# Normalisations and spectral mixing of three batches moved from the tail of a transformer block into slots of the attention streams, on one Trainium2 core

## Chip, core and metric
The kernel runs on one core of a Trainium2 chip. The metric is the device time of one execution in microseconds; less is better. An execution's time is some 2 us more than its span, which the profile counts from the first instruction to the last.

## What is computed
Four batches of 1024 tokens with 128 channels go through attention (16 heads of 64, a bias that depends on the distance of two tokens) and a spectral feed-forward part. Both stand between two normalisations and a residual sum.

```python
x = x + layernorm(attention(layernorm(x)))      # softmax(q k^T / 8 + bias[h]) v, then @ Wo + bo
x = x + layernorm(ffn(layernorm(x)))            # real(ifft(fft(x) @ w)) + bias: one real 128x128 matrix M
```

The part on attention runs for each (batch, head). Everything behind it (three normalisations per batch, two sums, one product with M) is small, and token by token: a batch needs nothing of another.

## The kernel before
**Streams.** The five engines have written-out orders. Strings such as `POOL_ORDER` give one period of an engine's work, letter by letter; `turns` (L106) repeats a string for 39 periods, and an index that lies outside a letter's range is left out. One period is one pair of heads of one batch: 8 pairs by 4 batches are 32 pairs, so periods 0 to 7 are batch 0, 8 to 15 batch 1, and so on. What the letters are: `1` scores for the row maximum (L636), `2` scores for the softmax (L654), `V` the product with v (L669 to L671), `R` row maximum (L839), `N` near bias (L851), `E` exponential (L742), `H` its high half in f16 (L759), `L` its low half on POOL (L809), `q`, `v` projections, `m` maxima turned (L680, copied out by DVE's L870 once per head), `t` the output turned (L715), `y` its product with Wo (L724), added up by DVE in `ys` (L903). A period has 16 tiles of 128x1024 scores. All engines read the next instruction only when the one before has been issued, so the strings decide who waits behind whom.

**One buffer for small products.** `aux`, one PSUM bank, is used by q, v, t, y, m, x in turn; `AUX` numbers the turns, and each waits until the one before it is free.

**Jobs.** The first normalisation of batches 1 to 3 runs in six slots (a slot is a period): `JOBS` names a batch and a half of it (512 tokens) per slot. In slot s the job's statistics are taken on DVE (`s`, `dve_norm`, L913 to L916); ACT then makes a guess of 1/sqrt by Ln and Exp (`n`, `act_norm`, L795, L797), and POOL refines it by seven small operations (`a`, `pool_scale`, L818 to L829). In slot s+1 ACT's `n` scales the tokens (L790), and in s+2 PE turns them (`x`, `pe_tokens`, L735), ACT and DVE copy them out as `xh` and `xl`.

**Tail.** When the last `y` is summed up, the streams end and the tail begins: `ROUNDS` orders twelve normalisations (kind k = 0 of the attention's result, 1 of the first sum, 2 of the mixed result; four batches each) of 1024 tokens. For each, DVE takes statistics (L493, L497, L500), ACT a root (L522), DVE the reciprocal (L503) and the shift (L516), ACT scales (L528) or, for k = 1, DVE (L510). POOL adds (L544, L548), PE turns and mixes (L557, L564, L565), ACT copies (L537), SP writes the result (L571). The tokens x are read again into the memory of PP, which is free by then.

Of the kernel before, what the change touches and what calls it, by code (L numbers as in the profile page):

```python
# [23 lines left out]
ACT = mybir.ActivationFunctionType  # L24
# [32 lines left out]
SP_ORDER = 'TTWQKmm'  # L57
SP_FIRST = {'T': 2, 'W': 1, 'Q': 1, 'K': 1, 'm': 1}
# [69 lines left out]
def build(nc, x, wq, wkv, wo, bo, rel, wr, wi, fbias, onehot, steps, block_mask, dft, low, out):  # L128
    ctx = ExitStack()
    with ctx:  # L130
# [278 lines left out]
        def dve_first(dve):  # L409
# [38 lines left out]
            for which in range(2):  # L448
# [15 lines left out]
        ROUNDS = [[(0, 0)], [(0, 1)], [(0, 2), (1, 0)], [(0, 3), (1, 1)], [(1, 2), (2, 0)], [(1, 3), (2, 1)],  # L464
                  [(2, 2)], [(2, 3)]]
        order = [norm for norms in ROUNDS for norm in norms]
        scaled_order = [norm for norm in order if norm[0] != 1]
        x1 = Pf[:, 0:BLOCKS * D].rearrange("p (g d) -> p g d", d=D)
        xn1 = [Pf[:, 8192 + 1024 * i:9216 + 1024 * i] for i in range(2)]
        xt1 = [Pf[:, 10240 + 1024 * i:11264 + 1024 * i] for i in range(2)]  # L470
        x_back = sem("x_back")
        t_dve = sem("t_dve")
        var_ready, sd_back, scale_ready = sem("var_ready"), sem("sd_back"), sem("scale_ready")
        yn_ready, x1_ready, zn_ready = sem("yn_ready"), sem("x1_ready"), sem("zn_ready")
        xn1_ready, tr1_done, xt1_done, z_done = (sem(s) for s in ("xn1_ready", "tr1_done", "xt1_done", "z_done"))
        o_ready, out_done = sem("o_ready"), sem("out_done")
        outv = out.rearrange("b (t p) d -> p (b t) d", p=128)

        def in_tiles(a):
            return a.rearrange("p (g d) -> p g d", d=D)  # L480


        def dve_round(dve, norms):
            before = order.index(norms[0])
            own = (2 * NT + 1) * before
            for k, b in norms:
                if k == 1:
                    dve.wait_ge(x1_ready, b + 1)
                if k == 2:
                    dve.wait_ge(z_done, b + 1)  # L490
                src = (ys[:, of(b), :], x1[:, of(b), :], in_tiles(st[b % 2][:, :]))[k]
                for g in range(NT):
                    nc.vector.bn_stats(st6[:, b * NT + g, :], src[:, g, :]).then_inc(t_dve, 1)  # L493
# [7 lines left out]
            for k, b in norms:  # L501
# [4 lines left out]
                if k == 1:  # L506
                    if b >= 2:
                        dve.wait_ge(tr1_done, b - 1)
# [536 lines left out]
```

## Time and profile before

| what | before |
|---|---|
| median of 3 runs | 1352.23 us (1351.4 to 1352.54) |
| the profiled execution | 1351.89 us, its span 1349.8 us |
| PE busy | 1270.8 us, 94% |
| ACT busy | 1185.1 us, 88% |
| DVE busy | 1143.5 us, 85% |
| POOL busy | 1132.2 us, 84% |

The profiled execution is 0.34 us under the median. Busy shares are means over the whole span. The streams fill nearly all of it; in the last slices PE's share falls off, and there the engines take turns.

### The profile page before, as it was taken

The page shows a single profiled execution, that of the slowest core. Times are in us where ns is not written, and L with a number is a line of the kernel's source. Part 1 is how long each engine was busy: PE and PEld are TensorE (multiplying, and loading weights), DVE is VectorE, ACT ScalarE, POOL GpSimd, SP SyncE. Part 2 cuts the span into 40 slices and gives each one's busy share as a digit, 9 for nine tenths or more (in the row PEclk, how much of TensorE's full clock was granted, in tenths as well). Part 3 has the DMA queues.
Part 4 walks back from the last instruction along what each step waited for, and adds up shares of the span by engine and source line. Part 5 has one row for each costly group of instructions (what it writes and reads, how often), then busy time and mean ns, then how long its engine had stood idle before and what let it go on. Part 6 is the DMA issues. An engine that isn't in the chain of part 4 may idle for free.

```text
span 1349.8 us, 42316 instructions
## 1 busy us (share of the span) xinstructions
PE 1270.8 (94%) x17554; PEld 824.0 (61%) x17554; DVE 1143.5 (85%) x2968; ACT 1185.1 (88%) x1426; POOL 1132.2 (84%) x588
## 2 busy tenths in 40 slices
PE   4799999999999999999999999999999999999734
PEld 2256666666666666666666666666666666666634
DVE  6888999988888888888888988888898888887285
ACT  5699999999999999999999999999999999999554
POOL 8499898899888988889888988898888888898622
PEclk8899999999999999999999999999999999999867
DMA  6633222333332222333322223333322223330202
GB/s 187 184 92 91 64 69 53 89 92 91 91 90 66 73 61 78 92 91 91 91 80 73 68 55 91 92 91 91 91 70 73 66 68 91 92 91 2 65 0 63
DMA packets 66655, 109.63 MB, mean 81 GB/s; under 512 B 10944, under 2 KB 29376, under 8 KB 66464
## 3 DMA queue, kind: packets, MB, share of 16 engines
q1 hardware_dynamic: 65824, 106.08, 29.3%
q8 instruction: 138, 2.26, 0.7%
q10 hardware_dynamic: 640, 0.86, 0.3%
q14 instruction: 53, 0.43, 0.1%
HBM read 53.06 MB, written 3.24 MB: 42 GB/s over the span
## 4 chain that ended last, share of the span: by engine, by line
PE 82%; POOL 6%; ACT 4%; issue 3%; DVE 2%; SPq 2%; DMA 1%; POOLq 0%; ACTq 0%; DVEq 0%
PE st L654 20%; PE pre L654 10%; PE pv L669 10%; PE pv L671 9%; PE pv L670 8%; PE st L636 6%; PE aux L694 6%; POOL PP L809 5%; PE aux L724 4%; PE pre L636 3%; PE aux L705 2%; PE aux L715 2%; ACT P L742 1%; ACT PP L759 1%; POOL ys L548 1%
## 5 line engine op out<-in xcount | busy, mean ns | idle before, releaser
L809 POOL TENSOR_TENSOR PP<-P,PP 128x1024 f16<-128x1024 f32 x512 | 1077.2, 2137 | 152.4 <-ACT PP L759 150.5
L759 ACT ACTIVATE PP<-P 128x1024 f16<-128x1024 f32 x512 | 524.7, 1053 | 1.0
L669 PEld LDWEIGHTS pv<-V,PP 128*128 128x128 f16 x4096 | 379.6, 99 | 96.9 <-issue 64.5
L839 DVE CUSTOM_DVE_ANT_0 st<-st,toep 128x1024 f32<-128x1024 f32 x342 | 421.8, 1247 | 7.5 <-issue 6.8
L669 PE MATMUL pv<-V,PP 128*128 128x65 f16 x4096 | 420.8, 193 | 6.4 <-POOL PP L809 4.9
L670 PE MATMUL pv<-V,PP 128*128 128x64 f16 x4096 | 419.5, 193 | 0.0
L671 PE MATMUL pv<-V,PP 128*128 128x65 f16 x4096 | 418.3, 195 | 0.0
L670 PEld LDWEIGHTS pv<-V,PP 128*128 128x128 f16 x4096 | 381.5, 97 | 25.2
L671 PEld LDWEIGHTS pv<-V,PP 128*128 128x128 f16 x4096 | 381.9, 98 | 0.0
L742 ACT ACTIVATE P<-st 128x1024 f32<-128x1024 f32 x341 | 346.0, 1024 | 26.3 <-DVE st L851 21.9
L654 PE MATMUL st<-q,k 128*128 128x512 f16 x1364 | 342.1, 380 | 2.5 <-ACT P L742 1.6
L839 DVE CUSTOM_DVE_ANT_0 pre<-pre,toep 128x1024 f32<-128x1024 f32 x170 | 212.1, 1248 | 3.0 <-issue 2.9
L654 PEld LDWEIGHTS st<-q,k 128*128 128x128 f16 x1364 | 122.1, 98 | 144.0 <-ACT P L742 12.1
L851 DVE TENSOR_TENSOR st<-st,near 128x308 f32<-128x308 f32 (+1 forms) x341 | 160.0, 469 | 45.5 <-PE st L654 42.6
L742 ACT ACTIVATE P<-pre 128x1024 f32<-128x1024 f32 x171 | 175.1, 1024 | 11.2 <-DVE pre L851 8.8
L654 PE MATMUL pre<-q,k 128*128 128x512 f16 x684 | 176.0, 380 | 2.3 <-ACT P L742 1.3
L636 PE MATMUL st<-k,q 64*128 64x512 f16 x684 | 123.7, 388 | 8.3 <-DVE mcol L839 4.0
L878 DVE SCALAR_TENSOR_TENSOR loT<-aux,hiT 128x512 f16<-128x512 f32 x124 | 85.3, 688 | 31.7 <-ACT hiT L766 28.3
L654 PEld LDWEIGHTS pre<-q,k 128*128 128x128 f16 x684 | 61.1, 98 | 73.8 <-ACT P L742 7.5
L851 DVE TENSOR_TENSOR pre<-pre,near 128x308 f32<-128x308 f32 (+1 forms) x171 | 80.2, 469 | 23.8 <-PE pre L654 22.5
L766 ACT ACTIVATE hiT<-aux 128x512 f16<-128x512 f32 x124 | 73.7, 594 | 16.4 <-PE aux L694 14.6
L724 PEld LDWEIGHTS aux<-wos,OT 128*128 128x128 f32 x512 | 64.4, 191 | 16.3 <-ACT OT L780 12.0
(140 smaller groups left out, 1317.4 us busy)
## 6 DMA issues: line engine op xcount, KB each, us to landing
toep<-brow_d SPq DMA_DIRECT2D x64, 480.0 KB, 4.6
q<-hiT SPq DMA_DIRECT2D x128, 128.0 KB, 2.3
k<-hiT SPq DMA_DIRECT2D x124, 128.0 KB, 2.3
near<-erow_d SPq DMA_DIRECT2D x64, 154.0 KB, 4.3
q<-loT SPq DMA_DIRECT2D x64, 128.0 KB, 2.4
k<-loT SPq DMA_DIRECT2D x64, 128.0 KB, 2.4
k<-far_d SPq DMA_DIRECT2D x62, 64.0 KB, 2.0
out<-ys SPq DMA_DIRECT2D x4, 512.0 KB, 3.2
```

The source lines that it names most:

```text
L636: last = nc.tensor.matmul(dst[:, 512 * half:512 * half + 512], high[rows, u % 4, 128 * tile:128 * tile + 128], k1[rows, u % 4, 512 * half: ...
L654: last = nc.tensor.matmul(dst[:, 512 * half:512 * half + 512], kk[:, u % 4, 128 * tile:128 * tile + 128], qq[:, u % 4, 512 * half:512 * ha ...
L669: nc.tensor.matmul(acc, PP[:, u % 2, j, 0, part], v[:, DH:2 * DH + 1], start=(j == 0), stop=False)
L670: nc.tensor.matmul(acc[:, 0:DH], PP[:, u % 2, j, 0, part], v[:, 0:DH], start=False, stop=False)
L671: last = nc.tensor.matmul(acc, PP[:, u % 2, j, 1, part], v[:, DH:2 * DH + 1], start=False, stop=(j == NT - 1))
L724: last = nc.tensor.matmul(aux[:, 128 * g:128 * g + 128], OT[:, 128 * g:128 * g + 128], wos[:, s // 2 % PAIRS, :], start=True, stop=True)
L742: nc.scalar.activation(P32[:, a % RING, :], scores(('2', a))[:, :], ACT.Exp).then_inc(exp_done, 1)
L759: nc.scalar.activation(PP[:, u % 2, j, 0, :], P32[:, a % RING, :], ACT.Copy).then_inc(ph_done, 1)
L809: nc.gpsimd.tensor_tensor(PP[:, u % 2, j, 1, :], P32[:, a % RING, :], PP[:, u % 2, j, 0, :], ALU.subtract).then_inc(lo_done, 1)
L839: nc.vector.tensor_tensor_reduce(out=banks[:, :], in0=banks[:, :], in1=toep[:, u % 3, 128 * tile:128 * tile + N], scale=1.0, scalar=-3.0e3 ...
L851: nc.vector.tensor_tensor(banks[:, lo:hi], banks[:, lo:hi], near[:, u % 4, lo - first:hi - first], ALU.add).then_inc(near_done, 1)
L878: nc.vector.scalar_tensor_tensor(out=loT[:, which, part], in0=aux[:, :], scalar=(QSCALE, KSCALE)[which] / WSCALE, in1=hiT[:, which, part], ...
```

## The change
The jobs become of four kinds. Kind `x` is the old one (slots 0 to 5). For each of batches 0, 1, 2, once its last pair has been summed up, slots 9, 17 and 25 and those behind hold the tail's work in halves of 512 tokens: kind 0 (slots +0, +1), kind 1 (+2, +3), kind 2 (+5, +6), 18 jobs in all. They use the same letters s, n, a with the same instructions as an x job; behind kind 1, `x` turns the half (one ACT copy, no DVE part) and the new letter work of `z`, which was in the strings without a use, multiplies it by M (`pe_mix`) and adds the bias on DVE (`dve_mix`). POOL's `a` gets the residual sum of the job before (`pool_add`, 12 in all) ahead of its seven small operations. SP reads the batch's tokens again (`X`) and writes its result (`O`) at the end of periods 9, 17, 25 and 17, 25, 33. `ys` has blocks for four batches: the tokens read again and the normalised half go to blocks that are free at the time (`FRESH`, `SPARE`).

The last batch stays behind the streams, in two halves (half 1 first), with the old ways of statistics and root; its sums are DVE's now (`dve_add`), and POOL has nothing there.

```diff
-SP_ORDER = 'TTWQKmm'
-SP_FIRST = {'T': 2, 'W': 1, 'Q': 1, 'K': 1, 'm': 1}
+SP_ORDER = 'TTWQKmmOX'
+SP_FIRST = {'T': 2, 'W': 1, 'Q': 1, 'K': 1, 'm': 1, 'O': 0, 'X': 0}
 COUNT = {'1': NT * UNITS, '2': NT * UNITS, 'V': NT * UNITS, 'R': NT * UNITS, 'N': NT * UNITS, 'E': NT * UNITS,
          'H': NT * UNITS, 'L': NT * UNITS, 'G': 2 * UNITS, 'm': UNITS, 'q': 4 * ITERS, 'v': 2 * ITERS, 't': 2 * ITERS,
          'y': 2 * ITERS, 'T': UNITS, 'W': ITERS, 'Q': ITERS, 'K': ITERS}
-SLOTS = ITERS + 3
 TOKENS = 2 * (B - 1)
-JOBS = {slot: (1 + slot // 2, slot % 2) for slot in range(TOKENS)}
+ENDED = {b: PAIRS * (b + 1) + 1 for b in range(B - 1)}
+JOBS = {slot: ('x', 1 + slot // 2, slot % 2) for slot in range(TOKENS)}
+for b, slot in ENDED.items():
+    for kind, later in ((0, 0), (1, 2), (2, 5)):
+        for half in range(2):
+            JOBS[slot + later + half] = (kind, b, half)
 JOB = {slot: place for place, slot in enumerate(JOBS)}
-USED = {'s': set(JOBS), 'n': {slot + d for slot in JOBS for d in (0, 1)},
-        'x': {slot + 2 for slot in range(TOKENS)}, 'z': set(), 'a': set(JOBS)}
+ADD = {slot: place for place, slot in enumerate(slot for slot in JOBS if JOBS[slot][0] in (0, 2))}
+FED = {slot + 2 for slot in JOBS if JOBS[slot][0] in ('x', 1)}
+USED = {'s': set(JOBS), 'n': {slot + d for slot in JOBS for d in (0, 1)}, 'x': FED,
+        'z': {slot for slot in FED if slot >= PAIRS}, 'a': set(JOBS) | {slot + 1 for slot in ADD},
+        'X': set(ENDED.values()), 'O': {slot + PAIRS for slot in ENDED.values()}}
+FRESH, SPARE = (3, 3, 0), (2, 0, 1)
...
+        LAST = B - 1
+        HALVES = (1, 0)
+        TURN = {(k, half): 2 * k + place for k in range(3) for place, half in enumerate(HALVES)}
+        xt1 = {1: OT[:, :], 0: Pf[:, 0:512]}
...
-        def dve_round(dve, norms):
...
-        def act_round(act, norms):
...
-        def pool_tail(pool):
...
+        def dve_stats(dve, k, half):
+            turn = TURN[k, half]
+            groups = last_half(LAST, half)
+            if k == 0:
+                dve.wait_ge(aux_free, AUX['y', 2 * ITERS - 1 - half] + 1)
+                src = ys[:, groups, :]
+            elif k == 1:
+                dve.wait_ge(x1_ready, HALVES.index(half) + 1)
+                src = ys[:, last_half(1, half), :]
+            else:
+                dve.wait_ge(z_done, HALVES.index(half) + 1)
+                src = in_tiles(pre[:, 512 * half:512 * half + 512])
+            for g in range(4):
+                nc.vector.bn_stats(st6[:, groups.start + g, :], src[:, g, :]).then_inc(t_dve, 1)
+            dve.wait_ge(t_dve, 9 * turn + 4)
+            for g in range(groups.start, groups.stop):
+                nc.vector.bn_aggr(mv[:, g, :], st6[:, g, :]).then_inc(t_dve, 1)
+            dve.wait_ge(t_dve, 9 * turn + 8)
+            nc.vector.tensor_scalar(rs[:, groups], mv[:, groups, 1], EPS, None, ALU.add).then_inc(var_ready, 1)
+            dve.wait_ge(sd_back, turn + 1)
+            nc.vector.reciprocal(rs[:, groups], sd[:, groups]).then_inc(t_dve, 1)
+            dve.wait_ge(t_dve, 9 * turn + 9)
+            nc.vector.scalar_tensor_tensor(out=nm[:, groups], in0=mv[:, groups, 0], scalar=-1.0, in1=rs[:, groups],
+                                           op0=ALU.mult, op1=ALU.mult).then_inc(scale_ready, 1)
+        def dve_add(dve, k, half):
+            own, kept = ys[:, last_half(LAST, half), :], ys[:, last_half(1, half), :]
+            dve.wait_ge(tail_norm, TURN[k, half] + 1)
+            if k == 0:
+                dve.wait_ge(fresh_in[LAST], 16)
+                nc.vector.tensor_tensor(kept, kept, own, ALU.add).then_inc(x1_ready, 1)
+            else:
+                nc.vector.tensor_tensor(own, kept, own, ALU.add).then_inc(o_ready, 1)
+        def dve_tail(dve):
+            dve_stats(dve, 0, 1)
+            dve_stats(dve, 0, 0)
+            dve_add(dve, 0, 1)
+            dve_stats(dve, 1, 1)
+            dve_add(dve, 0, 0)
+            dve_stats(dve, 1, 0)
+            dve_stats(dve, 2, 1)
+            dve_stats(dve, 2, 0)
+            dve_add(dve, 2, 1)
+            dve_add(dve, 2, 0)
+        def act_root(act, k, half):
+            groups = last_half(LAST, half)
+            act.wait_ge(var_ready, TURN[k, half] + 1)
+            nc.scalar.activation(sd[:, groups], rs[:, groups], ACT.Sqrt).then_inc(sd_back, 1)
+        def act_scale(act, k, half):
+            groups = last_half(LAST, half)
+            act.wait_ge(scale_ready, TURN[k, half] + 1)
+            src = (ys[:, groups, :], ys[:, last_half(1, half), :], in_tiles(pre[:, 512 * half:512 * half + 512]))[k]
+            for g in range(4):
+                at = groups.start + g
+                last = nc.scalar.activation(ys[:, at, :], src[:, g, :], ACT.Identity, bias=nm[:, at:at + 1], scale=rs[:, at:at + 1])
+            last.then_inc(tail_norm, 1)
+        def act_turned(act, half):
+            act.wait_ge(tr1_done, HALVES.index(half) + 1)
+            nc.scalar.activation(xt1[half], st[half][:, 0:512], ACT.Copy).then_inc(xt1_done, 1)
+        def act_tail(act):
+            nc.scalar.preload_act_table(ACT.Sqrt)
+            for half in HALVES:
+                act_root(act, 0, half)
+                act_scale(act, 0, half)
+            act_root(act, 1, 1)
+            act_scale(act, 1, 1)
+            act_root(act, 1, 0)
+            act_turned(act, 1)
+            act_scale(act, 1, 0)
+            act_turned(act, 0)
+            for half in HALVES:
+                act_root(act, 2, half)
+                act_scale(act, 2, half)
...
         def pe_tail(pe):
             pe.wait_ge(fb_in, 32)
-            for b in range(B):
-                pe.wait_ge(xn1_ready, b + 1)
-                if b >= 1:
-                    pe.wait_ge(xt1_done, b)
-                for g in range(NT):
-                    last = nc.tensor.transpose(pre[:, 128 * g:128 * g + 128], xn1[b % 2][:, 128 * g:128 * g + 128], ident)
+            for place, half in enumerate(HALVES):
+                pe.wait_ge(tail_norm, TURN[1, half] + 1)
+                for g in range(4):
+                    last = nc.tensor.transpose(st[half][:, 128 * g:128 * g + 128], ys[:, LAST * NT + 4 * half + g, :], ident)
                 last.then_inc(tr1_done, 1)
-                if b >= 2:
-                    pe.wait_ge(zn_ready, b - 1)
-                pe.wait_ge(xt1_done, b + 1)
-                for g in range(NT):
-                    dst = st[b % 2][:, 128 * g:128 * g + 128]
-                    nc.tensor.matmul(dst, xt1[b % 2][:, 128 * g:128 * g + 128], M[:, :], start=True, stop=False)
+            for place, half in enumerate(HALVES):
+                pe.wait_ge(xt1_done, place + 1)
+                for g in range(4):
+                    dst = pre[:, 512 * half + 128 * g:512 * half + 128 * g + 128]
+                    nc.tensor.matmul(dst, xt1[half][:, 128 * g:128 * g + 128], M[:, :], start=True, stop=False)
                     last = nc.tensor.matmul(dst, ident, fb[:, :], start=False, stop=True)
                 last.then_inc(z_done, 1)
         def sp_tail(sp):
+            for place, half in enumerate(HALVES):
+                sp.wait_ge(o_ready, place + 1)
+                sp.dma_start(outv[:, last_half(LAST, half), :], ys[:, last_half(LAST, half), :]).then_inc(result_out[LAST], 16)
             for b in range(B):
-                sp.wait_ge(o_ready, b + 1)
-                sp.dma_start(outv[:, of(b), :], ys[:, of(b), :]).then_inc(out_done, 16)
-            sp.wait_ge(out_done, 16 * B)
+                sp.wait_ge(result_out[b], 32 if b == LAST else 16)
...
+            def sp_tokens(sp, slot):
+                b = slot // PAIRS - 1
+                if b == 0:
+                    sp.wait_ge(aux_free, AUX['x', TOKENS + 1] + 1)
+                elif b == 1:
+                    sp.wait_ge(add_done, ADD[ENDED[0] + 6] + 1)
+                else:
+                    sp.wait_ge(result_out[0], 16)
+                sp.dma_start(ys[:, of(FRESH[b]), :], xv[:, of(b), :]).then_inc(fresh_in[b], 16)
+            def sp_result(sp, slot):
+                b = slot // PAIRS - 2
+                sp.wait_ge(add_done, ADD[ENDED[b] + 6] + 1)
+                sp.dma_start(outv[:, of(b), :], ys[:, of(b), :]).then_inc(result_out[b], 16)
...
+            def pe_mix(pe, slot):
+                kind, b, half = JOBS[slot - 2]
+                group = SPARE[b] * NT + 4 * half
+                wait(pe, aux_free, max(AUX['z', slot], AUX['x', slot] + 1))
+                for g in range(4):
+                    last = nc.tensor.matmul(aux[:, 128 * g:128 * g + 128], ys[:, group + g, :], M[:, :], start=True, stop=True)
                 last.then_inc(aux_done, 1)
...
                 if slot - 1 in JOBS:
-                    b, half = JOBS[slot - 1]
+                    kind, b, half = JOBS[slot - 1]
+                    group = b * NT + 4 * half
+                    src = dst = group
+                    if kind == 1:
+                        src, dst = FRESH[b] * NT + 4 * half, SPARE[b] * NT + 4 * half
+                        if b >= 1:
+                            act.wait_ge(result_out[b - 1], 16)
                     act.wait_ge(scale_done, JOB[slot - 1] + 1)
                     i = JOB[slot - 1] % 2
                     for g in range(4):
-                        blk_ = ys[:, b * NT + 4 * half + g, :]
-                        last = nc.scalar.activation(blk_, blk_, ACT.Identity, bias=jnm[i][:, g:g + 1], scale=jrs[i][:, g:g + 1])
+                        last = nc.scalar.activation(ys[:, dst + g, :], ys[:, src + g, :], ACT.Identity,
+                                                    bias=jnm[i][:, g:g + 1], scale=jrs[i][:, g:g + 1])
                     last.then_inc(norm_done, 1)
...
             def act_tokens(act, slot):
-                b, half = JOBS[slot - 2]
-                at = b * N + 512 * half
+                kind, b, half = JOBS[slot - 2]
                 act.wait_ge(aux_done, AUX['x', slot] + 1)
-                nc.scalar.activation(xh[:, at:at + 512], aux[:, :], ACT.Copy).then_inc(xh_done, 1)
+                if kind == 'x':
+                    at = b * N + 512 * half
+                    nc.scalar.activation(xh[:, at:at + 512], aux[:, :], ACT.Copy).then_inc(xh_done, 1)
+                else:
+                    group = SPARE[b] * NT + 4 * half
+                    nc.scalar.activation(ys[:, group:group + 4, :], in_tiles(aux[:, :]), ACT.Copy).then_inc(aux_free, 1)
             def pool_low(pool, a):
...
+            def pool_add(pool, slot):
+                kind, b, half = JOBS[slot]
+                group, fresh = b * NT + 4 * half, FRESH[b] * NT + 4 * half
+                own, kept = ys[:, group:group + 4, :], ys[:, fresh:fresh + 4, :]
+                pool.wait_ge(norm_done, JOB[slot] + 1)
+                if kind == 0:
+                    pool.wait_ge(fresh_in[b], 16)
+                nc.gpsimd.tensor_tensor(own if kind == 2 else kept, kept, own, ALU.add).then_inc(add_done, 1)
...
+                if n == PAIRS * (B - 1):
+                    dve.wait_ge(add_done, ADD[ENDED[1] + 6] + 1)
...
             def dve_norm(dve, slot):
+                kind, b, half = JOBS[slot]
+                job = JOB[slot]
+                i = job % 2
+                group = (FRESH[b] if kind == 1 else b) * NT + 4 * half
+                if kind == 'x':
                     dve.wait_ge((x1_in, x2_in, x3_in)[b - 1], 16)
+                elif kind == 0:
+                    dve.wait_ge(aux_free, AUX['y', 2 * PAIRS * (b + 1) - 1] + 1)
+                elif kind == 1:
+                    dve.wait_ge(add_done, ADD[slot - 2] + 1)
+                else:
+                    dve.wait_ge(aux_free, AUX['z', slot - 1] + 1)
+                wait(dve, norm_done, job - 1)
+                for g in range(4):
+                    nc.vector.bn_stats(jst[i][:, g, :], ys[:, group + g, :]).then_inc(spread_done, 1)
+                dve.wait_ge(spread_done, 8 * job + 4)
+                for g in range(4):
+                    nc.vector.bn_aggr(jmv[i][:, g, :], jst[i][:, g, :]).then_inc(spread_done, 1)
+            def dve_mix(dve, slot):
+                kind, b, half = JOBS[slot - 2]
+                group = b * NT + 4 * half
+                dve.wait_ge(aux_done, AUX['z', slot] + 1)
+                nc.vector.tensor_tensor(ys[:, group:group + 4, :], in_tiles(aux[:, :]),
+                                        fb[:, :].unsqueeze(1).to_broadcast([128, 4, D]), ALU.add).then_inc(aux_free, 1)
...
-                sp.wait_ge(pv_done, 2 * (UNITS - 1))
-                sp.dma_start(x1, xv).then_inc(x_back, 16)
+                sp.wait_ge(aux_free, AUX['z', ENDED[2] + 5] + 1)
+                sp.dma_start(ys[:, of(1), :], xv[:, of(LAST), :]).then_inc(fresh_in[LAST], 16)
...
-                pool_tail(pool)
+                        if index - 1 in ADD:
+                            pool_add(pool, index - 1)
+                        if index in JOBS:
+                            pool_scale(pool, index)
             @block.vector
             def _(dve):
...
```

On POOL the streams ended, before, with all low halves in one row of 423 and eight sums in the tail. The rows around the last two low-half groups, before (L809 the low half, L818 to L829 the seven operations of the last x job, L544 and L548 the tail's sums):

```order
L825 TENSOR_TENSOR lst<-lst 128x4
L827 TENSOR_TENSOR lst<-lst 128x4
L829 TENSOR_SCALAR lst<-lst 128x4
L809 TENSOR_TENSOR PP<-P,PP 128x1024 x423
L544 TENSOR_TENSOR PP<-PP,ys 128x1024 x4
L548 TENSOR_TENSOR ys<-ys,PP 128x1024 x4
```

And now (L862 the low half, L873 the residual sum, L880 to L891 the seven operations):

```order
L862 TENSOR_TENSOR PP<-P,PP 128x1024 x16
L873 TENSOR_TENSOR ys<-ys 128x512
L880 TENSOR_SCALAR lst<-lst 128x4
L881 TENSOR_TENSOR lst<-lst 128x4
L883 TENSOR_TENSOR lst<-lst 128x4
L885 TENSOR_SCALAR lst<-lst 128x4
L887 TENSOR_TENSOR lst<-lst 128x4
L889 TENSOR_TENSOR lst<-lst 128x4
L891 TENSOR_SCALAR lst<-lst 128x4
L862 TENSOR_TENSOR PP<-P,PP 128x1024 x7
L873 TENSOR_TENSOR ys<-ys 128x512
```

A sum and a scale job of batch 2 now stand ahead of POOL's last seven low halves, and one sum behind them.

On ACT, the same place of the last period, before (L759 high half, L742 exponential):

```order
L742 ACTIVATE P<-pre 128x1024
L742 ACTIVATE P<-st 128x1024 x2
L759 ACTIVATE PP<-P 128x1024 x3
L742 ACTIVATE P<-pre 128x1024
L742 ACTIVATE P<-st 128x1024 x2
```

And now (L802 high half, L785 exponential, L838 the scaling of a job's half, L844 and L846 the guess of the next):

```order
L785 ACTIVATE P<-pre 128x1024
L785 ACTIVATE P<-st 128x1024 x2
L802 ACTIVATE PP<-P 128x1024 x2
L838 ACTIVATE ys<-ys,lst 128x128 x4
L844 ACTIVATE lst<-lst 128x4
L846 ACTIVATE lst<-lst 128x4
L802 ACTIVATE PP<-P 128x1024
L785 ACTIVATE P<-pre 128x1024
L785 ACTIVATE P<-st 128x1024 x2
```

Six instructions of a job stand ahead of the third high half.

## Rows read from the trace of the kernel before
**Rows 1.** The page: the span, and its first section for PE.

```profile
span 1349.8 us, 42316 instructions
...
PE 1270.8 (94%) x17554; PEld 824.0 (61%) x17554; DVE 1143.5 (85%) x2968; ACT 1185.1 (88%) x1426; POOL 1132.2 (84%) x588
```

**Rows 2.** Chain of waits, the end: start us, us, what.

```profile
1253.78 16.78 POOL PP L809 x8
...
1285.99 0.69 DVE ys L903
1286.68 1.56 DVE stat L493 x8
...
1288.26 0.65 DVE stat L497 x8
...
1289.62 0.18 DVE stat L516
1289.83 3.18 ACT ys L528 x8
```

**Rows 3.** Timeline of POOL in the tail: start, us, engine, line, operation.

```profile
1293.15 2.34 POOL L544 TENSOR_TENSOR PP<-PP,ys 128x1024 f32<-128x1024 f32 x1 [22.61 <-ACT ys L528]
...
1343.78 2.34 POOL L548 TENSOR_TENSOR ys<-ys,PP 128x1024 f32<-128x1024 f32 x1 [3.73 <-ACT ys L528]
```

**Rows 4.** Timeline of DVE: the second L870 of three periods.

```profile
233.59 0.28 DVE L870 TENSOR_SCALAR mrow<-aux 8x128 f16<-8x128 f32 x1 [0.16 <-PE aux L680]
272.40 0.28 DVE L870 TENSOR_SCALAR mrow<-aux 8x128 f16<-8x128 f32 x1 [0.16 <-PE aux L680]
310.99 0.28 DVE L870 TENSOR_SCALAR mrow<-aux 8x128 f16<-8x128 f32 x1 [0.16 <-PE aux L680]
```

**Rows 5.** Busy time by stretch, two periods: length, PE, PEld, DVE, ACT, POOL, clock, DMA.

```profile
233.59:272.40 38.81, 38.64 (x547) 25.19 (x546) 35.30 (x91) 37.20 (x48) 35.15 (x24) 1.00 0.30 80
425.95:464.13 38.18, 38.18 (x543) 24.72 (x542) 33.42 (x82) 35.03 (x41) 33.66 (x17) 1.00 0.30 81
```

**Rows 6.** Timeline of PE around an x group and around a y group.

```profile
168.50 0.60 PE L735 MATMUL aux<-identity,ys 128*128 128x128 f32 x4
168.94 0.19 PE L669 MATMUL pv<-V,PP 128*128 128x65 f16 x1
...
1187.02 1.15 PE L724 MATMUL aux<-wos,OT 128*128 128x128 f32 x8
1188.10 0.39 PE L636 MATMUL pre<-k,q 64*128 64x512 f16 x2
```

**Rows 7.** Timeline of ACT: a job's n, and the end of the streams.

```profile
177.76 1.64 ACT L790 ACTIVATE ys<-ys,lst 128x128 f32<-128x128 f32 x4
179.30 0.29 ACT L795 ACTIVATE lst<-lst 128x4 f32<-128x4 f32 x1
179.62 0.20 ACT L797 ACTIVATE lst<-lst 128x4 f32<-128x4 f32 x1
...
1251.73 1.02 ACT L742 ACTIVATE P<-st 128x1024 f32<-128x1024 f32 x1 [0.67 <-POOL PP L809]
```

**Rows 8.** Timeline of PE behind that n.

```profile
183.14 0.60 PE L654 MATMUL pre<-q,k 128*128 128x512 f16 x2 [0.17 <-ACT P L742]
```

**Rows 9.** Timeline of POOL: low halves around a job's seven operations (left out).

```profile
224.32 2.15 POOL L809 TENSOR_TENSOR PP<-P,PP 128x1024 f16<-128x1024 f32 x1 [2.04 <-ACT PP L759]
...
228.46 14.69 POOL L809 TENSOR_TENSOR PP<-P,PP 128x1024 f16<-128x1024 f32 x7
```

**Rows 10.** Timeline of DVE in the tail, beside the first row of Rows 3.

```profile
1293.38 2.14 DVE L516 SCALAR_TENSOR_TENSOR stat<-stat 128x8 f32<-128x8 f32 x1
```

**Rows 11.** Busy time by stretch in the tail, columns as in Rows 5.

```profile
1288.00:1303.00 15.00, 0.00 (x0) 0.00 (x0) 13.39 (x75) 8.46 (x24) 4.68 (x2) 0.55 0.00 0
```

**Rows 12.** DMA issues: KB each, median us from issue to landing.

```profile
out<-ys SPq DMA_DIRECT2D x4, 512.0 KB, 3.2
ys<-L_attn_x SPq DMA_DIRECT2D x3, 512.0 KB, 6.5
```

More of the change, by code:

```diff
@@ L462, in dve_first @@
                                            op0=ALU.mult, op1=ALU.subtract).then_inc(wl_done, 1)
[L464 to L469, printed above, removed]
@@ L470, in build @@
[L470 to L471 removed]
+        add_done = sem("add_done")
+        fresh_in = [sem(f"fresh_in{b}") for b in range(B)]
+        result_out = [sem(f"result_out{b}") for b in range(B)]
         t_dve = sem("t_dve")
         var_ready, sd_back, scale_ready = sem("var_ready"), sem("sd_back"), sem("scale_ready")
[L474 to L475 removed]
@@ L539, in pool_tail, with last_half @@
-        def pool_tail(pool):
-            pool.wait_ge(x_back, 16)
-            for k, b in scaled_order:
-                if k == 0:
-                    pool.wait_ge(yn_ready, b + 1)
-                    nc.gpsimd.tensor_tensor(x1[:, of(b), :], x1[:, of(b), :], ys[:, of(b), :], ALU.add).then_inc(x1_ready, 1)
-                else:
-                    pool.wait_ge(zn_ready, b + 1)
-                    pool.wait_ge(x1_ready, b + 1)
-                    nc.gpsimd.tensor_tensor(ys[:, of(b), :], ys[:, of(b), :], x1[:, of(b), :], ALU.add).then_inc(o_ready, 1)
+        def last_half(batch, half):
+            return slice(batch * NT + 4 * half, batch * NT + 4 * half + 4)
@@ L729, in pe_tokens @@
             def pe_tokens(pe, slot):
-                b, half = JOBS[slot - 2]
+                kind, b, half = JOBS[slot - 2]
+                group = (b if kind == 'x' else SPARE[b]) * NT + 4 * half
                 wait(pe, aux_free, AUX['x', slot])
@@ L734, in pe_tokens @@
                 for g in range(4):
-                    last = nc.tensor.transpose(aux[:, 128 * g:128 * g + 128], ys[:, b * NT + 4 * half + g, :], ident)
+                    last = nc.tensor.transpose(aux[:, 128 * g:128 * g + 128], ys[:, group + g, :], ident)
+                last.then_inc(aux_done, 1)
+            def pe_mix(pe, slot):
[4 more added lines that the diff above has]
+                    last = nc.tensor.matmul(aux[:, 128 * g:128 * g + 128], ys[:, group + g, :], M[:, :], start=True, stop=True)
                 last.then_inc(aux_done, 1)
@@ L963, in _ @@
                         pe_tokens(pe, index)
+                    elif what == 'z':
+                        pe_mix(pe, index)
                     else:
@@ L985, in _ @@
                         act_out(act, index)
-                for norms in ROUNDS:
-                    act_round(act, norms)
+                act_tail(act)
             @block.gpsimd
@@ L1016, in _ @@
                         dve_norm(dve, index)
+                    elif what == 'z':
+                        dve_mix(dve, index)
                     elif what == 'x':
```

78 lines of the change are left out of this document (11 added, 67 removed).

## Prediction
> **What bounds the kernel now.** Read the page first: the span is 1349.8 us and PE is busy for 94% of it [rows 1]. In the streams that share is complete: a period without a job lasts 38.18 us and PE works for 38.18 of them, while ACT works 35.03, POOL 33.66 and DVE 33.42 [rows 5]. So in the streams an addition to PE costs its full time, and one to another engine costs only what its order makes somebody wait.
>
> Then follow the chain of waits to its end [rows 2]. The streams finish with eight low halves on POOL without a gap, to 1270.56, then PE's last products; the last sum of the attention's result ends at 1286.68. From there to the end of the span is 63.1 us of tail, in which engines take turns: statistics on DVE, scaling on ACT, a sum on POOL that ends at 1346.1 [rows 3], then 3.7 us for the last write. This tail is what the change shortens, and the streams pay for it.
>
> **The tail, new.** Take y, the end of the last sum, as zero. One normalisation of eight tiles takes 3.15 us from its first statistic (1286.68) to the start of scaling (1289.83), with 2.2 us in the two statistics rows, and 3.18 us for scaling [rows 2]. Half as many tiles: 3.15 - 1.1 = 2.05 and 1.6. A sum of half the 2.34 us size [rows 3] I take at 0.65 on DVE.
> - k=0: half 1 scaled at 3.65. Half 0's statistics lie beside it, but its root stands behind that scaling on ACT: 0.7 for root, reciprocal and shift, then 1.6, at 5.95.
> - Sum of half 1 at 4.95, its statistics 1.4 more, at 6.35; root and the rest 0.7 (ACT is free from 5.95), scaled (k=1) at 8.65. Half 0's sum and statistics lie beside it.
> - PE turns half 1. Four turned tiles take 0.44 us at full clock [rows 6]. The granted clock between 1288 and 1303 us, where PE was idle in the same way, was a mean of 0.55 [rows 11], so I take the lower level, 1.2 GHz: 1.0, at 9.7. ACT's copy 0.6, then ACT scales half 0, at 11.95. PE turns it, at 13.0. PE's list has both turns ahead of both mixes, so half 1's mix starts only now.
> - A mix has eight products for four tiles. A y group has four and takes 1.08 us at 2.4 GHz [rows 6]: 2.2 per half, or 3.6 to 4.3 at 1.2 GHz. I take 3.6: 16.6 and 20.3.
> - k=2 of half 0: 2.1, scaling 1.5, sum 0.65, at 24.6; last write as before, 3.7: **28.3 us**.
>
> Tail: 28.3 - 63.1 = **-34.8 us**. At full clock the turns and mixes shrink by 3.0, to 25.3.
>
> Does x, read again for the last batch, come in time? SP issues it behind the write of batch 2 (`O` of period 33), which waits for POOL's last sum, so at about 1277 on the old time scale. A read of this size takes 6.5 us [rows 12]: 1283.5. The first sum needs it at y + 4.3, about 1295. It is hidden, with 12 us to spare. The table load for the root lies before y and costs nothing.
>
> **PE in the streams.** Each of three batches adds two `x` groups and two `z` groups. An x group holds PE for 168.94 - 168.50 = 0.44 us. A `z` has the form of a y group, 1188.10 - 1187.02 = 1.08 us [rows 6]. 6 x (0.44 + 1.08) = **+9.1 us**. DVE's bias sum of a z (0.69 us, like L903 in rows 2) stands behind two maxima; PE has two `V` groups between z and the next user of `aux`, so it is hidden; if it were not, 6 x 0.7 = 4 us.
>
> **ACT in the streams.** A full `n` (scaling one job, guessing the next) takes 2.1 us, 177.76 to 179.82 [rows 7]. What does it cost today? Between L870 rows, a period with s, a full n, a and x lasts 272.40 - 233.59 = 38.81 us, the next, with the scaling part and x alone, 310.99 - 272.40 = 38.59 [rows 4]. The latter is 38.18 + 0.44 within 0.03: x costs its PE time, the scaling nothing. The rest, 0.22, is the full n, and it shows as PE waiting 0.17 for an exponential [rows 8]. Full n's come in slots 10, 11, 12, 15 of batch 0 and in the like of the others: 12, of which the last (31) is costed below. 11 x 0.22 = **+2.4 us**.
>
> **POOL in the streams.** POOL leaves the low halves for 228.46 - 226.47 = 2.0 us for its seven operations [rows 9], and that costs nothing seen. A sum of 512 tokens in front is half of 2.34 [rows 3], with its start 1.25. So in eight slots (10, 11, 15 and alike, without 31) the hole is 3.3 us, in two (16, 24) 1.25. In a job's period POOL is idle for 38.81 - 35.15 = 3.7 us [rows 5], so the load fits, but ACT's exponential needs the low half four tiles back, and holes are not made good at once. From below it costs nothing; from above each of ten sums costs its whole 1.25, 12.5 us. The nearest row is ACT's: 2.1 us put into an engine with 3.1 idle cost 0.22. POOL's hole is larger, so I take 0.3 for each of the eight: **+2.4 us** (0 to 12.5).
>
> **The last period.** Here POOL is the bound, without a gap from 1253.78 to 1270.56 [rows 2], and slot 31's work comes into it. Sum and scale job ahead of the last seven low halves: 3.3 us, in full. Ahead of that, ACT's full n stands before a high half that POOL will soon want: 2.0 us less ACT's idle 0.67 at 1251.73 [rows 7], 1.2 to 1.3. Together **+4.5 us** (3.3 to 5.5). POOL's last sum of 1.25 has nobody waiting but SP.
>
> **A rule against it.** Beside a POOL sum at 1293.15, DVE's L516 took 2.14 us [rows 10]; alone it took 0.18 [rows 2]. Would POOL's sums, moved beside DVE, hold it there? If all 12 did for 1.25 us, +15 us. DVE's instructions in the streams read one operand from PSUM (maxima, near bias, sums), and L809 has run beside them all along, on 84% of the span. So I add nothing; the new tail has no POOL work at all. The Trainium skill, SBUF — State Buffer, "SBUF: two separate sides", says that a DVE instruction with two SBUF inputs and a GpSimd one lock each other out of a shared port pair for a whole instruction. By that rule the streams' DVE work is free of it, and the trace agrees (2.14 against 0.18 for an instruction with SBUF inputs).
>
> **Sum.** -34.8 + 9.1 + 2.4 + 2.4 + 4.5 = -16.4 us against the profiled execution's 1351.89, which is 0.34 under the median. **1335.5 us.**
>
> **Rivals.**
> - *Full clock, free holes.* PE's clock is up for the mixes (-3.0), the POOL holes cost nothing (-2.4), the end costs 3.3 (-1.2): 1329. For: POOL's 2.0 us holes cost nothing. Against: the idle PE's clock [rows 11]. Chance 0.14.
> - *The holes pass through.* POOL's sums cost 1.25 each (+10), the rest as above: 1345.5. For: the order is tight, PE waits after only 2.1 us on ACT. Against: POOL's 3.7 idle us. Chance 0.17.
> - *Slower: a chain through ACT, POOL and back that doesn't recover.* If a slot's n (2.1) and hole (3.3) were charged in full, 11 x 2.1 + 8 x 3.3 = 49.5 instead of 4.8: 1380. Its place is the exponential behind the fourth low half; it decides from where the 19 charges come to more than 21 us, 1.1 each. Against: today's six jobs are charged 0.22. Chance 0.05.
> - *It isn't taken out.* A wait I read as long satisfied (fresh tokens, results written, a free block) holds an engine for some us in each batch and eats the gain: 1350 to 1354. The distances I find are 12 us or more. Chance 0.04.
>
> **Numbers.** The forecast has 0.60. The range reaches from the first rival to the second: 1329 to 1346. About 0.2% (2.7 us) is what a measurement can tell from no change: faster 0.92, same 0.03, slower 0.05.
>
> **What would show it.** Right: a tail from the last L967 sum to the end near 28 us; periods with z and x about 1.5 us longer; periods with a full n and a POOL sum 38.4 to 38.9; the last low half about 4.5 us later than the streams' shift; clock near 0.5 in the mixes. Wrong: PE waiting for exponentials by 1 us or more in slots 10, 11, 15; a wait of DVE for the fresh tokens.

## The result and the profile after

The changed kernel takes **1335.99 us** (1335.69 to 1336.29, 4 runs) against 1351.82 us before: ratio 0.988, 95% interval 0.987 to 0.990. That is 15.8 us less; 16.4 were forecast, 1335.5 us. The profiled execution has a span of 1334.5 us, 15.3 less than before.

The page of the changed kernel, its first section (rows of before: [rows 1]):

```profile
span 1334.5 us, 42427 instructions
## 1 busy us (share of the span) xinstructions
PE 1266.2 (95%) x17506; PEld 818.8 (61%) x17506; DVE 1135.6 (85%) x2932; ACT 1201.0 (90%) x1492; POOL 1153.9 (86%) x718
```

ACT and POOL work longer than before, and the kernel is faster: the work went from a place where engines took turns to one where PE covers most of it.

The timeline of DVE gives the periods, by the same instruction as in [rows 4], now L932:

```profile
464.76 0.28 DVE L932 TENSOR_SCALAR mrow<-aux 8x128 f16<-8x128 f32 x1 [0.16 <-PE aux L713]
...
503.89 0.28 DVE L932 TENSOR_SCALAR mrow<-aux 8x128 f16<-8x128 f32 x1 [0.16 <-PE aux L713]
...
543.03 0.28 DVE L932 TENSOR_SCALAR mrow<-aux 8x128 f16<-8x128 f32 x1 [0.16 <-PE aux L713]
...
582.61 0.28 DVE L932 TENSOR_SCALAR mrow<-aux 8x128 f16<-8x128 f32 x1 [0.16 <-PE aux L713]
...
1244.90 0.28 DVE L932 TENSOR_SCALAR mrow<-aux 8x128 f16<-8x128 f32 x1 [0.16 <-PE aux L713]
```

Period 11 (from 464.76) lasts 39.13 us and period 12 39.14, against 38.18 for one without a job; period 13, with an x and a mix, 39.58. The row of 1244.90, where period 31 starts, stood at 1227.79 before, so the streams are 17.1 us longer by then. The timeline of POOL at their end:

```profile
1272.06 2.14 POOL L862 TENSOR_TENSOR PP<-P,PP 128x1024 f16<-128x1024 f32 x1 [1.23 <-ACT PP L802]
1274.15 1.26 POOL L873 TENSOR_TENSOR ys<-ys 128x512 f32<-128x512 f32 x1
...
1277.40 14.65 POOL L862 TENSOR_TENSOR PP<-P,PP 128x1024 f16<-128x1024 f32 x7
1292.01 1.26 POOL L873 TENSOR_TENSOR ys<-ys 128x512 f32<-128x512 f32 x1
```

The last low half ends at 1292.05, 21.5 us later than the 1270.56 of [rows 2]; the last period adds 4.4 to the 17.1. Its parts are in the rows: POOL waits 1.23 us for ACT, whose high half stands behind a job's scaling and guess, and between two low halves POOL spends 3.3 us (1274.15 to 1277.40) on the sum and the seven operations. The tail's chain of waits (start us, us, what):

```profile
1307.79 0.69 DVE ys L967
1308.48 0.79 DVE stat L504 x4
...
1315.52 1.66 ACT ys L548 x4
1317.31 1.10 PE st L575 x4
1318.44 0.60 ACT OT L553
1319.03 1.54 ACT ys L548 x4
1320.62 1.12 PE st L575 x4
...
1324.72 0.44 PE pre L582 x2
1325.18 0.90 DVE stat L504 x4
...
1330.98 0.69 DVE ys L523
```

The tail is now 1334.5 - 1308.48 = 26.0 us long, against 63.1. PE's first mix lies between the second L575, which turns half 0, and 1325.18. The granted clock there, and in PE's last products (columns as in [rows 11]):

```profile
1287.70:1301.30 13.60, 9.15 (x158) 8.67 (x159) 0.61 (x2) 0.56 (x2) 5.57 (x4) 0.50 0.28 78
1311.60:1325.10 13.50, 5.57 (x25) 5.20 (x26) 5.37 (x29) 7.12 (x19) 0.00 (x0) 0.50 0.01 1
1325.20:1332.00 6.80, 1.83 (x16) 1.64 (x15) 4.75 (x24) 3.33 (x10) 0.00 (x0) 1.00 0.13 39
```

Both turnings and the first mix ran at 1.2 GHz (0.50), the second mix at 2.4.

So the account of the spans is, in us: tail -37.1, streams to period 30 +17.1, last period +4.4, PE's last products +0.3 (16.4 us from the last low half to the last sum, 16.1 before); sum -15.3.

### The profile page after: what moved, and what is told of

It is laid out like the page before. It is cut to its first block, busy times and chain, and to the rows that moved or that the text cites. A ratio compares the mean times of both kernels' runs of the same rounds, so it can differ in the third digit from the quotient of the medians.

```text
span 1334.5 us, 42427 instructions
## 1 busy us (share of the span) xinstructions
PE 1266.2 (95%) x17506; PEld 818.8 (61%) x17506; DVE 1135.6 (85%) x2932; ACT 1201.0 (90%) x1492; POOL 1153.9 (86%) x718
## 4 chain that ended last, share of the span: by engine, by line
PE 57%; POOL 24%; ACT 10%; issue 5%; DVE 2%; SPq 2%; DMA 1%; POOLq 0%; ACTq 0%; DVEq 0%
POOL PP L862 22%; PE st L687 14%; PE pre L687 7%; PE pv L702 6%; PE pv L704 6%; PE pv L703 6%; PE st L669 4%; PE aux L727 4%; ACT PP L802 4%; PE aux L757 3%; ACT P L785 3%; PE pre L669 2%; ACT ys L838 2%; PE aux L748 2%; PE aux L738 1%
## 5 line engine op out<-in xcount | busy, mean ns | idle before, releaser
L862 POOL TENSOR_TENSOR PP<-P,PP 128x1024 f16<-128x1024 f32 x512 | 1077.8, 2136 | 124.2 <-ACT PP L802 121.1
L802 ACT ACTIVATE PP<-P 128x1024 f16<-128x1024 f32 x512 | 525.3, 1055 | 1.0
L785 ACT ACTIVATE P<-st 128x1024 f32<-128x1024 f32 x341 | 346.4, 1025 | 32.9 <-DVE st L913 21.7
L785 ACT ACTIVATE P<-pre 128x1024 f32<-128x1024 f32 x171 | 175.2, 1025 | 14.3 <-DVE pre L913 9.2
L809 ACT ACTIVATE hiT<-aux 128x512 f16<-128x512 f32 x124 | 73.7, 595 | 13.5 <-PE aux L727 12.2
```

The lines of the kernel that those rows point to most:

```text
L785: nc.scalar.activation(P32[:, a % RING, :], scores(('2', a))[:, :], ACT.Exp).then_inc(exp_done, 1)
L802: nc.scalar.activation(PP[:, u % 2, j, 0, :], P32[:, a % RING, :], ACT.Copy).then_inc(ph_done, 1)
L862: nc.gpsimd.tensor_tensor(PP[:, u % 2, j, 1, :], P32[:, a % RING, :], PP[:, u % 2, j, 0, :], ALU.subtract).then_inc(lo_done, 1)
```

## Experiments

All are edits of the changed kernel (1336.0 us). A time below is a median of 4 runs, and the runs of one kernel spread by up to 4 us. Each kernel has one profile, and two stretches differ between these profiles also where no edit touches them:

- Near the start the granted clock falls to 1.2 GHz and is back at 2.4 at 45 us in the changed kernel, at 50 to 51 in others; the first whole period (from the L932 row near 41 us) lasts 36.4 us to 39.0.
- Around the last low half it is at 1.2 GHz from 1287.5 to 1301.5 us in the changed kernel, and from the last low half to the last sum it takes 16.4 us. With the tiny sum it is low from 1284 to 1291, and the same work takes 14.5; the split, last-job and later-guess runs have 14.6, the run with sums on DVE 14.2.

That the runs of one kernel spread for the same reason is likely, but not shown, and why the clock rises earlier in some kernels than in others stays open. Terms are therefore read from the profiles, period by period (the middle periods repeat within 0.03 us in nearly all cases), and a median that agrees to 1 us may do so by chance.

### The sum on POOL, without its work

```diff
-                nc.gpsimd.tensor_tensor(own if kind == 2 else kept, kept, own, ALU.add).then_inc(add_done, 1)
+                dst = own if kind == 2 else kept
+                nc.gpsimd.tensor_tensor(dst[:, 0, 0:4], kept[:, 0, 0:4], own[:, 0, 0:4], ALU.add).then_inc(add_done, 1)
```

> The changed kernel (1336.0 us) with POOL's twelve sums cut from 512 to 4 columns; the rest of each sum is left out, every wait stays. Theory A (POOL's hole of sum and seven operations makes ACT's exponentials of the next period wait): periods 11, 12, 16, 19, 20, 24, 27, 28 lose 0.4 to 0.6 us each, 3 to 5 us in the streams, and the last period 1.1: 1330 to 1332. Theory B (ACT's scaling and guess are what lengthens these periods, POOL's sum is covered): only the last period's 1.1: about 1334.9.

Measured: 1330.25 us (1329.26 to 1333.35). Periods 11, 12, 16, 19, 20, 24, 27, 28 lost 0.38 to 0.73 us each, 5.0 together, and no other period from 9 on changed; the last period lost 1.05. Theory A holds, at the upper end of its range (0.4 to 0.6 were expected of each period). Each of these periods follows a slot in which POOL has a sum. But a sum alone costs nothing: in slots 16 and 24 POOL has a sum without the seven operations, and periods 17 and 25 behind them last 38.18 to 38.19 us with the sum, full or tiny. Only the hole of both together, 3.3 us, is too long. In the changed kernel's period 11 the timeline of ACT has three exponentials that POOL holds up, 1.1 us together; with the tiny sum none of that period waits for POOL:

```profile
467.24 1.02 ACT L785 ACTIVATE P<-pre 128x1024 f32<-128x1024 f32 x1 [0.26 <-POOL PP L862]
...
473.51 1.02 ACT L785 ACTIVATE P<-st 128x1024 f32<-128x1024 f32 x1 [0.56 <-POOL PP L862]
...
484.06 1.02 ACT L785 ACTIVATE P<-st 128x1024 f32<-128x1024 f32 x1 [0.26 <-POOL PP L862]
```

The hole opens at the end of one period and is paid in the next.

### The sum in POOL's own gap

```diff
-POOL_ORDER = 'LLLLLLLLLaLLLLLLL'
-POOL_FIRST = {'L': 0, 'a': 0}
+POOL_ORDER = 'LLLLLLLLpLaLLLLLLL'
+POOL_FIRST = {'L': 0, 'a': 0, 'p': 0}
...
-        'z': {slot for slot in FED if slot >= PAIRS}, 'a': set(JOBS) | {slot + 1 for slot in ADD},
+        'z': {slot for slot in FED if slot >= PAIRS}, 'a': set(JOBS), 'p': {slot + 1 for slot in ADD},
```

> POOL's sum stands one low half earlier than the seven operations, where POOL waits 2.0 us for ACT in every period. Theory A: as the run with the tiny sum in the streams, nothing in the last period (POOL has no idle time there): 1331 to 1333. Theory B: 1336, no difference.

Measured: 1330.87 us (1328.07 to 1332.12). The periods are those of the tiny sum to within 0.01 us, so the same 5.0 us came back with the sums computed in full. DVE's rows around period 11:

```profile
464.31 0.28 DVE L932 TENSOR_SCALAR mrow<-aux 8x128 f16<-8x128 f32 x1 [0.16 <-PE aux L713]
...
502.75 0.28 DVE L932 TENSOR_SCALAR mrow<-aux 8x128 f16<-8x128 f32 x1 [0.16 <-PE aux L713]
```

38.44 us instead of 39.13. The cost was the sum's place, in one hole with the seven operations, not its duration.

The last period shows a miss of the expectation: nothing was to come back there, and it became 1.2 us shorter (from its L932 row to the end of the last low half 45.94, against 47.15). POOL did have idle time in it, the 1.23 us that it waits for ACT at 1272.06 in the changed kernel; the sum now lies in that wait.

### The mix twice

```diff
-                for g in range(4):
+                for g in (0, 1, 2, 3, 0, 1, 2, 3):
                     last = nc.tensor.matmul(aux[:, 128 * g:128 * g + 128], ys[:, group + g, :], M[:, :], start=True, stop=True)
```

> Each of the six mixes in the streams does its four products twice (same result). If the streams are bound by PE through and through: six times 0.96 us, 5.8 us more, 1341.8. If PE's addition in these periods only fills waits (the periods with a mix had no wait for POOL left): clearly less than 5.8, down to 0.

Measured: 1340.62 us (1339.6 to 1342.09), 4.6 more; in the profiles the six periods with a mix last 40.48 instead of 39.58, 0.90 us each, 5.4. Even there the streams are PE's, and work put on PE is paid nearly in full.

### The sum on DVE

```diff
+            def dve_sum(dve, slot):
...
+                dve.wait_ge(norm_done, JOB[slot] + 1)
...
+                nc.vector.tensor_tensor(own if kind == 2 else kept, kept, own, ALU.add).then_inc(add_done, 1)
...
                     elif what == 's':
-                        dve_norm(dve, index)
+                        if index - 2 in ADD:
+                            dve_sum(dve, index - 2)
+                        if index in JOBS:
+                            dve_norm(dve, index)
```

> The twelve sums run on DVE, two slots behind their job, ahead of the statistics that need them; POOL has its seven operations alone. If DVE's sum (two operands in SBUF) runs beside POOL's low halves unhindered: 0.69 us each, the streams gain 3 to 5 us as with the tiny sum, the last period 1.2, and a sum in the tail costs 0.7: 1331 to 1332. If the two engines hold each other off, as POOL's sum and DVE's shift did in the tail of the kernel before (2.14 for 0.18 us): a sum takes up to 2.8 us, the row maxima behind it are late and PE waits about 1 us in each of ten slots: 1338 to 1345.

Measured: 1340.5 us (1339.87 to 1341.26), slower than with POOL's sums. Periods 11 and 12 last 39.48 us, where they have 38.44 without POOL's sum. Durations by line (ns: min/median/max), first the sums, then POOL's low halves:

```profile
L873 DVE TENSOR_TENSOR ys<-ys x12: 681/1378/2339, 479.8 to 1310.1; 128x512 f32<-128x512 f32 x12
```

```profile
L862 POOL TENSOR_TENSOR PP<-P,PP x512: 2117/2136/2604, 53.9 to 1293.9; 128x1024 f16<-128x1024 f32 x171
```

One sum lay in the tail, beside no work of POOL: 0.68 us. The eleven that began during a low half took twice as long or more, and the low half behind each took 2.57 to 2.60, while in the changed kernel none takes more than 2.17. The first sum and the two low halves around it:

```profile
479.82 1.38 DVE L873 TENSOR_TENSOR ys<-ys 128x512 f32<-128x512 f32 x1
478.52 4.68 POOL L862 TENSOR_TENSOR PP<-P,PP 128x1024 f16<-128x1024 f32 x2
```

The sum begins 1.30 us into a low half of 2.13 and ends 0.55 behind that one's end; the next low half takes 2.59. So the sum waited for the running low half, and the next low half for the sum. The two engines hold each other off. The Trainium skill, SBUF — State Buffer, "SBUF: two separate sides", says so for a DVE instruction with two inputs in SBUF; the trace agrees.

The price in the streams is 3.1 us more than with POOL's sums (periods 9 to 30), 8.1 more than without them. Not all of the slower time comes from the two engines' meeting. The tail is 28.3 us long instead of 26.0: the last sum lies in it now, the last batch's tokens are read only behind that sum, and DVE waits 1.31 us for them. In the changed kernel that read is issued at 1293.74 and first needed at 1312.62.

### The last job one slot later

```diff
-            JOBS[slot + later + half] = (kind, b, half)
+            JOBS[slot + later + half + (1 if (kind, b, half) == (2, B - 2, 1) else 0)] = (kind, b, half)
...
+                        if index == ENDED[2] + PAIRS:
+                            sp.wait_ge(aux_free, AUX['z', ENDED[2] + 5] + 1)
+                            sp.dma_start(ys[:, of(1), :], xv[:, of(LAST), :]).then_inc(fresh_in[LAST], 16)
```

> The changed kernel (1336.0 us), only that batch 2's very last job (kind 2, half 1) goes from slot 31 to slot 32: its seven operations on POOL and its scaling on ACT then lie behind the last low half, and the last batch's tokens are read before batch 2's result is written. In the last period POOL keeps one sum ahead of the last seven low halves (1.25 for 3.3 us) and ACT one scaling without the guess. If these stand on the path in full, as the prediction has it: 2.0 + 0.4 = 2.4 us less, 1333.6. If the last period's 4.7 us come from something else: 1336.

Measured: 1333.49 us (1331.89 to 1334.82). From the row at which the last period starts (1244.90 in the changed kernel) to the end of the last low half it is 44.70 us, against 47.15: 2.45 less, as expected. That the median is 2.5 less too is in part chance: the span of this profile is 4.4 less, with 1.8 behind the last low half, where the clock rose earlier, and 0.45 in the first period. In the last period POOL's seven operations and ACT's guess stood on the path in full.

### Products that keep PE's clock

```diff
+        def pe_warm(pe, count, users=('y', 2 * ITERS - 3)):
+            pe.wait_ge(aux_free, AUX[users] + 1)
+            for _ in range(count):
+                nc.tensor.matmul(aux[:, :], wh[:, 0:128], xh[:, 0:512], start=True, stop=True)
...
+                pe_warm(pe, (36, 8)[place], ('y', 2 * ITERS - 1))
                 pe.wait_ge(tail_norm, TURN[1, half] + 1)
...
+                    if a == 504 and j >= 5:
+                        pe_warm(pe, 7)
```

> PE gets products that nobody reads, into the free bank of the small products, where it waits: seven ahead of each of the last three waits for a low half, 36 ahead of the last batch's first turning, 8 ahead of the second. If they keep the granted clock at 2.4 GHz: the last products behind the last low half take 5.8 instead of 9.2 us, two turnings 0.5 less each, the first mix 1.7 less: 1336.0 - 6 = 1330. If the clock falls all the same, they cost what they take at 1.2 GHz beyond the waits: 1336 to 1345.

Measured: 1331.47 us (1331.39 to 1332.17). Busy time by stretch, the same two stretches or nearly:

```profile
1287.70:1301.30 13.60, 11.44 (x205) 7.83 (x205) 1.21 (x4) 2.87 (x7) 7.68 (x5) 1.00 0.28 78
1307.00:1327.00 20.00, 14.54 (x84) 8.67 (x84) 12.28 (x70) 11.71 (x32) 0.00 (x0) 1.00 0.01 3
```

The clock stayed at 2.4 GHz, to the last mix. From the last low half to the last sum it took 12.8 us instead of 16.4, the tail 23.4 instead of 26.0: 6.2 us less. The median is only 4.5 lower; the profiled execution's first whole period was 38.71 us against 36.84, a difference at the start that this edit doesn't touch. Of the 6.2 us, 1.8 lie in the products behind the last low half, where other kernels without these products had 14.5 to 14.6 as well; against those the edit is worth 4.4.

### The first mix ahead of the second turning

```diff
                     last = nc.tensor.transpose(st[half][:, 128 * g:128 * g + 128], ys[:, LAST * NT + 4 * half + g, :], ident)
                 last.then_inc(tr1_done, 1)
-            for place, half in enumerate(HALVES):
                 pe.wait_ge(xt1_done, place + 1)
```

Without that line the mix of a half stands in the first loop over the halves, behind its own turning and ahead of the next half's.

> PE's list in the tail: turn half 1, mix half 1, turn half 0, mix half 0 (instead of both turnings first). If PE's turning of half 0 was what the first mix waited for (it was ready 1.6 us before): the first mix starts 2.5 us earlier, its statistics and scaling are hidden; the second half's turning waits for it 2 us at 1.2 GHz, so the end is 0 to 1 us later than now unless the clock rises earlier: 1335 to 1337.

Measured: 1338.15 us (1337.12 to 1338.85), 2.2 us slower. The last sum's end at 1308.33 is as before. The first mix did start early (1318.93 instead of 1321.73), and its statistics began 2.4 us earlier. But both mixes then ran at 1.2 GHz, where the second had run at 2.4, and the statistics of the half mixed last began at 1328.07 instead of 1327.26. The tail is 27.0 us long instead of 26.0, as the expectation had it (0 to 1 later); the median lies above its 1337, and the other 1.2 us are in no trace. The order of the changed kernel is the better one, by 1.0 us as far as the traces show.

### The guess away from the scaling on ACT

```diff
-ACT_ORDER = 'HqHEEqEHqHHExEHHEEEHHnvHEEvEHHEtHEHtHEHEqE'
+ACT_ORDER = 'HqHEEqEHqHHExEHHEEEHHnvHEEvEHHEgtHEHtHEHEqE'
...
-USED = {'s': set(JOBS), 'n': {slot + d for slot in JOBS for d in (0, 1)}, 'x': FED,
+USED = {'s': set(JOBS), 'n': {slot + 1 for slot in JOBS}, 'g': set(JOBS), 'x': FED,
...
+            def act_guess(act, slot):
```

> The changed kernel (1336.0 us), only ACT's guess (Ln and Exp, 0.5 us) goes out of its place behind the scaling, where ACT has 1.6 us free before it copies v, to a place ahead of the first turned output. If the 0.25 to 0.56 us of periods 10, 15, 18, 23, 26 come from scaling and guess together (2.1 us) not fitting into ACT's gap of 1.6: these periods fall to 38.2 to 38.3, all eleven such slots give back 0.25 to 0.35 each, about 3 us: 1333. If the scaling alone is what holds PE up: nothing, 1336. If the guess delays the turned output instead: up to 0.3 more in each of 24 slots, 1336 to 1343.

Measured: 1328.74 us (1328.2 to 1330.56), 7.3 less. Periods 15, 18 and 23 fell to 38.18 or 38.19, periods 10 and 26 to 38.32 and 38.28, periods 3 to 5, with jobs of kind x, from 38.80 to 38.60. Periods 11 and 12 keep part of POOL's price, at 38.83 and 38.71. Over periods 9 to 30 that is 4.1 us, over 1 to 8 1.2, in the last 0.4. So the first reading holds: scaling and guess together didn't fit. The changed kernel's ACT in slot 10 shows it without a gap:

```profile
447.74 1.64 ACT L838 ACTIVATE ys<-ys,lst 128x128 f32<-128x128 f32 x4
449.28 0.28 ACT L844 ACTIVATE lst<-lst 128x4 f32<-128x4 f32 x1
449.59 0.21 ACT L846 ACTIVATE lst<-lst 128x4 f32<-128x4 f32 x1
449.71 0.59 ACT L817 ACTIVATE V<-aux 128x512 f16<-128x512 f32 x1
```

That is 5.7 us that the edit gives. The profile is 1.8 us shorter at the end as well, where the granted clock was back at 2.4 GHz earlier (1292.5 instead of 1301.5 us), and 2.0 longer in the first period; other kernels had both without this edit, so the rest of the 7.3 is not the edit's.

### Together

> Split sum, last job in slot 32 and the products that keep PE's clock, together. The parts added up: 1336.0 - 5.0 (streams, as the split run's periods showed) - 2.4 - 6 = 1322.6. If the clock's steps fall elsewhere: up to 1328.

Measured: 1322.99 us (1322.04 to 1324.47). In the profile the streams are 5.0 us shorter than the changed kernel's, the last period 3.3, PE's last products 3.4 and the tail 2.6; the first period is 0.5 longer.

> Split sum, last job in slot 32, the products that keep PE's clock (1323.0 us together), and the later guess. By the first reading 3 us less: 1320. By the others 1323 or more.

Measured: **1318.68 us** (1317.99 to 1320.32), ratio to the kernel before 0.976 (0.974 to 0.977): twice the change's gain. From period 9 on, all its jobs' periods without a mix or turning are between 38.18 and 38.44 us. The page:

```profile
span 1316.2 us, 42557 instructions
## 1 busy us (share of the span) xinstructions
PE 1270.5 (97%) x17571; PEld 817.3 (62%) x17571; DVE 1134.4 (86%) x2932; ACT 1201.2 (91%) x1492; POOL 1153.4 (88%) x718
```

## Why the prediction was right

The path was the one named: a shorter tail, paid for in four named places (PE, ACT, POOL, the last period). That the time came within 0.5 us is in part luck, since two terms were too small and two too large. The steps, in us:

| step | forecast | measured | where |
|---|---|---|---|
| tail | -34.8 | -37.1 | 26.0 for 28.3 |
| PE: x and mix | +9.1 | +8.4 | six periods of 39.58, 1.40 over 38.18 |
| ACT: full n | +2.4 | +3.7 | eleven periods of the tiny-sum run |
| POOL: sums | +2.4 | +5.0 | tiny sum, split |
| last period | +4.5 | +4.4 | the last job later gave back 2.45 of it |
| sum | -16.4 | -15.6 | -15.3 with 0.3 in PE's last products |

- **Tail.** The working came out step by step: the second scaling of half 1 was put at 8.65 after the last sum and ended at 1317.18 - 1308.48 = 8.7, the start of the second half's turning at 12.0 and began at 12.1, the first mix at 16.6 and ended at 16.7. From there it was 2.3 us too long: the clock was up for the second mix (1.9 us for the 3.7 taken), so that half 0's statistics began at 18.8 and not at 20.3, and the write of half a batch took 2.8 for 3.7.
- **PE.** A mix was taken as a y group, 1.08; it holds PE for 573.21 - 572.21 = 1.0 at most:

```profile
572.21 1.16 PE L778 MATMUL aux<-M,ys 128*128 128x128 f32 x8
573.21 0.19 PE L702 MATMUL pv<-V,PP 128*128 128x65 f16 x1
```

- **ACT.** The step "11 x 0.22" was mis-sized. The price was read in slots 2 to 5; in slots 10, 20 and 26 an exponential ahead of the n waits another 0.20 to 0.27 us for POOL, and the same 2.1 us cost 0.56, 0.59 and 0.52; in the other eight they cost 0.25. That they come from scaling and guess in one place, the later guess shows.
- **POOL.** The step "0.3 for each of the eight" was mis-sized, and the weakest: a value between 0 and 1.25, set by likeness to ACT's case. It is 0.38 to 0.73, a mean of 0.62. The two sums alone, put at nothing, cost nothing (periods 17 and 25). The mechanism was the one named, an exponential that waits for the low half four tiles back, but, with the periods cut at the L932 rows, it is not in the slots where PE was to wait (10, 11, 15) but in the periods behind them. The two undersized terms, 3.9 us, were offset by the tail and the mixes, 3.0.
- **The last period.** Both parts came as worked out: POOL's wait for ACT was 1.23 us (1.2 to 1.3), sum and seven operations 3.3.
- **The signs.** Periods with an x and a mix were 1.4 us longer, as forecast (1.5), and the last low half 4.4 later than the streams' shift. Two signs failed: periods with a full n and a sum lasted up to 39.14 us for the 38.4 to 38.9 named, and the clock was at 1.2 GHz in one mix of two.
- **The rule weighed.** POOL's sums took 1.26 to 1.28 us each, as worked out, and held DVE off nowhere: the longest instruction beside one was a row maximum of 1.26 us, for 1.25 on the mean. Put on DVE, the sums and the low halves hold each other off.
- **The rivals.** "Full clock" was half there: the clock was up for the second mix only. Its -3.0 was added up too small: by the prices of the working, two turnings at 0.44 for 1.0 and two mixes at 2.2 for 3.6 are 3.9, which puts that rival at 1328 and not 1329. "The holes pass through" was taken at 1.25 each for ten sums; half of that for eight. Of the waits read as satisfied none shows in the periods: those without a sum, a full n or a mix last 38.18 to 38.19.

## What to carry to other kernels

When one engine is busy for all of a steady stretch, work moved there from a tail costs little on the others only if it is put where they wait anyway: the same 1.25 us on POOL cost 0.6 where it stood in one hole with seven other operations, and nothing one low half earlier, or alone. Read the gaps of the engine in one period and place each piece in one, no longer than the gap; look for its price in the next period, since an engine with 3.7 us free in a period still hands on its delay. And what a short tail leaves is PE at half clock: products that nobody reads, put into its waits, gave 4.4 to 6.2 us here.

## What was not expected of the hardware

- Two instructions of DVE and POOL that both have two inputs in SBUF lengthen both, to a fixed pattern: the sum waits until the running low half ends (0.68 us became 1.38, once 2.34), and the next low half takes 2.57 to 2.60 for 2.14.
- The first whole period lasted between 36.4 and 39.0 us in the profiles of these kernels, with no edit there, and the time from the last low half to the last sum varied by 1.8 to 2.3 us with where the granted clock rose. Differences of 2 us between two kernels were better read from the middle periods than from medians of 4 runs.
